# Batch six taken to its sorted rows inside the last step, and another order of the tail, in an attention and mixture-of-experts kernel

**Profiler page.** The page is one execution under the profiler, slowest core; times in us unless marked ns, Lnnn a source line. Parts: engine busy times, 40 slices in busy tenths (PEclk is TensorE's granted clock), DMA queues, the critical chain, the costliest instruction groups (busy, mean ns, idle before and its releaser), DMA issues.

```text
span 185.4 us, 4599 instructions
## 1 busy us (share of the span) xinstructions
PE 171.8 (93%) x1540; PEld 118.0 (64%) x1540; DVE 118.9 (64%) x419; ACT 87.4 (47%) x187; POOL 98.3 (53%) x136
## 2 busy tenths in 40 slices
PE   7899889899999999999998999999999988999980
PEld 2566665577677677668776666656764446677750
DVE  0394855366698798746766876822978885456541
ACT  2253356675655475475564464674120035535510
POOL 7456461500791598498396094183146004776782
PEclk9999999999999999999999999999999999999997
DMA  4899889999900001001001001001002145676310
GB/s 145 244 366 336 263 286 366 344 342 349 311 33 0 4 0 59 4 0 61 0 4 59 2 4 59 4 21 40 0 0 87 59 116 150 173 195 211 136 32 29
DMA packets 17048, 22.68 MB, mean 122 GB/s; under 512 B 3223, under 2 KB 10879, under 8 KB 17025
## 3 DMA queue, kind: packets, MB, share of 16 engines
q1 hardware_dynamic: 14496, 18.00, 31.1%
q0 software_dynamic: 1680, 3.71, 5.7%
q10 hardware_dynamic: 850, 0.68, 1.3%
HBM read 9.59 MB, written 13.71 MB: 126 GB/s over the span
## 4 chain that ended last, share of the span: by engine, by line
PE 68%; DVE 16%; issue 6%; POOL 4%; ACT 3%; POOLq 1%; DVEq 0%; ACTq 0%
PE bank L1050 8%; PE bank L1090 7%; PE bank L1020 7%; PE s_ps L1000 7%; PE bank L1141 5%; PE bank L981 4%; PE bank L1077 4%; PE s_ps L1149 3%; PE s_ps L1141 3%; DVE x_sb L852 3%; PE bank L1059 3%; PE bank L1118 3%; DVE smax L672 3%; POOL out_dram L451 2%; PE s_ps L1132 2%
## 5 line engine op out<-in xcount | busy, mean ns | idle before, releaser
L565 ACT ACTIVATE probs<-s_ps 77x512 f32<-77x512 f32 x64 | 32.7, 591 | 21.0 <-PE s_ps L1004 21.0
L672 DVE TENSOR_REDUCE smax<-bank 128x4 f32<-128x308 f32 x64 | 26.1, 470 | 15.4 <-PE bank L981 15.4
L451 POOL DMA_INDIRECT out_dram<-ys,xs x21 | 20.7, 986 | 17.8 <-DVE ys L831 13.4
L364 POOL TENSOR_TENSOR rstd<-mv,minus_half 128x2 f32<-128x2 f32 x8 | 5.8, 729 | 41.0 <-DVE xrow L713 41.0
L1000 PE MATMUL s_ps<-qT,kz 32*77 32x256 f32 x256 | 24.5, 389 | 0.6 <-ACT nmaxT L536 0.6
L435 POOL DMA_INDIRECT sorted_x<-xrow,row x14 | 14.4, 1025 | 6.3 <-DVE row L775 3.3
L1020 PE MATMUL bank<-probs,vaug 77*32 77x256 f32 x256 | 17.2, 385 | 0.0
L1050 PE MATMUL bank<-xnT,wq_sb 128*128 128x256 f32 x64 | 15.4, 384 | 1.2 <-DVE smax L672 0.8
L1141 PE MATMUL bank<-we_sb,xsT 128*128 x56 | 15.2, 394 | 1.3 <-DVE xsT L825 0.9
L1090 PE MATMUL bank<-wo_sb,attnT 128*128 128x256 f32 x64 | 15.8, 390 | 0.5 <-DVE smax L672 0.5
L1000 PEld LDWEIGHTS s_ps<-qT,kz 32*77 32x77 f32 x256 | 12.0, 141 | 5.8 <-issue 4.8
(11 more groups left out here) (149 smaller groups left out, 329.7 us busy)
## 6 DMA issues: line engine op xcount, KB each, us to landing
sorted_x<-zeros SPq DMA_DIRECT2D x11, 783.0 KB, 12.4
xs<-sorted_x SPq DMA_DIRECT2D x21, 130.5 KB, 2.3
x_sb<-in_x_dram SPq DMA_DIRECT2D x8, 256.0 KB, 7.7
we_sb<-in_L_ffn_expert_w_dram SPq DMA_DIRECT2D x15, 128.0 KB
we_less<-in_L_ffn_expert_w_dram SPq DMA_DIRECT2D x8, 128.0 KB
ctx_sb<-in_ctx_dram ACTq DMA_DIRECT2D x2, 231.0 KB
out_dram<-ys,xs POOLq DMA_INDIRECT x21, 2.9
wq_sb<-in_L_xattn_Wq_dram SPq DMA_DIRECT2D x1, 256.0 KB, 4.9
```

Source lines behind the costliest of these rows:

```text
L451: g.indirect_dma_start(out_rows[:, :], bass.IndirectOffsetOnAxis(ap=xs[n % RING][:, TOKEN:TOKEN + 1].bitcast(U32), axis=0), ys[n % RING][: ...
L565: a.activation(probs[:, n % U].rearrange("p r s -> p (r s)"), s_ps[r][0:SK, :], ACT.Exp).then_inc(S["exp"], 1)
L672: v.tensor_reduce(smax[:, i, 4 * r:4 * r + 4], bank_of["mx", b, k][:, 0:4 * SK].rearrange("p (h k) -> p h k", k=SK), AX_X, ALU.max).then_i ...
```

**Timings so far.**

| what the profile of before shows | us |
|---|---|
| TensorE busy / VectorE / ScalarE / GpSimd | 171.8 / 118.9 / 87.4 / 98.3 |
| last step: `pv` of batch 6 starts, scores of batch 7 start | 117.6, 118.6 |
| batch 6: `wo` starts, second moments done | 127.8, 131.7 |
| ranking of batch 6 on TensorE | 139.9 |
| dense units 0 to 6 start on TensorE | 140.0 |
| `row` of batch 6 (L775); `tile_list` ends (`exp_of`, L815) | 141.1, 144.9 |
| first sorted tile is multiplied on TensorE | 153.6 |
| first and last GpSimd store of a tile begin (one every 1.29) | 154.6, 181.3 |
| a load of a sorted tile, from issue to landing (median) | 2.3 |
| one of GpSimd's norms with ALU.subtract (L376, x12); with ALU.add (L358, x16) | 1.223; 0.592 |
| a reduction or an elementwise operation of routing on VectorE | 0.17 |

**Computes.**

```python
x = x + xattn(layernorm(x), ctx)          # 16 heads of 16, softmax over the 77 context rows, then Wo + bo
# and then, on xt = layernorm(x), all 2048 tokens:
logits = xt @ router_w + router_b         # 8 experts
probs = softmax(logits)
gate, idx = max(probs), argmax(probs)     # top-1
e_out = xt @ expert_w[idx] + expert_b[idx]
x = x + gate[:, None] * e_out
```

**Modification.** Inside the last step, batch 6 now goes on past its attention: its output projection, second norm, transposition and router logits stand between the scores and the weighted sums of batch 7 on TensorE, and batch 5's router, logits and ranking stand there too. VectorE gets that work in the same step, including the copy of batch 6's transposed rows (`x2T_dve`, which ScalarE made before). GpSimd scatters batch 5 before batch 6's counts are known. In `TAIL`, the ranking of batch 6 comes first, then batch 7's attention with 19 warm units, then sorted tiles, with batch 7's norm and logits between tiles 1 and 3, and dense units one by one between groups of two to four tiles; three dense units stand at the end. The mean is stored with its sign turned so that GpSimd's (and VectorE's) norm uses `ALU.add`. A row in `xrow`, `sorted_x` and `xs` grows from 261 to 264 floats.

```diff
--- before.py
+++ after.py
@@ -57,7 +57,7 @@
 
 
     LESS, FROM = P, (0, P + 1)
-    ONE, STD, MEAN, GATE, TOKEN, ROW = DM, DM + 1, DM + 2, DM + 3, DM + 4, DM + 5
+    ONE, STD, MEAN, GATE, TOKEN, ROW = DM, DM + 1, DM + 2, DM + 3, DM + 4, DM + 8
     EVEN = P - P // 8
     NOWHERE = 1 << 20
 
...
@@ -206,8 +206,10 @@
 
             m, f, k = step + MAXI, step + FRONT, step + BACK
             if step == L:
-                plan = [("pv", k, 1), ("S", L, 0), ("S", L, 1), ("oT", k, 0), ("oT", k, 1), ("S", L, 2), ("S", L, 3),
-                        ("pv", L, 0), ("aT", k, 0), ("pv", L, 1)]
+
+                plan = [("pv", E, 1), ("S", L, 0), ("oT", E, 0), ("oT", E, 1), ("S", L, 1), ("x2T", E - 1, 0),
+                        ("aT", E, 0), ("lg", E - 1, 0), ("wo", E, 0), ("rank", E - 1, 0), ("S", L, 2), ("S", L, 3),
+                        ("pv", L, 0), ("x2T", E, 0), ("lg", E, 0), ("pv", L, 1)]
             elif step == -FRONT:
                 plan = [("ctx", 0, 0), ("keys", 0, 0), ("xT", 0, 0), ("keys", 0, 1), ("q", 0, 0), ("ctx", 1, 0),
                         ("v", 0, 0), ("mx", 0, 0), ("xT", 1, 0), ("v", 1, 0), ("keys", 1, 0), ("keys", 1, 1)]
@@ -229,10 +231,10 @@
             return [("dense", n, 0) for n in range(n0, n1)]
 
 
-        TAIL = [("x2T", E - 1, 0), ("oT", L, 0), ("oT", L, 1), ("wo", E, 0), ("aT", L, 0), ("lg", E - 1, 0),
-                ("wo", L, 0), ("warm", 4, 0), ("rank", E - 1, 0), ("warm", 8, 0), ("x2T", E, 0), ("warm", 1, 0), ("x2T", L, 0),
-                ("lg", E, 0), ("lg", L, 0), ("warm", 3, 0), ("rank", E, 0), *dense(0, 6), *tiles(0, 11), *dense(6, 7),
-                *tiles(11, ST), *dense(7, U)]
+        TAIL = [("rank", E, 0), ("oT", L, 0), ("oT", L, 1), ("warm", 5, 0), ("aT", L, 0), ("warm", 2, 0), ("wo", L, 0),
+                ("warm", 12, 0), *tiles(0, 2), ("x2T", L, 0), *tiles(2, 3), ("lg", L, 0), *tiles(3, 5), *dense(0, 1),
+                *tiles(5, 7), *dense(1, 2), *tiles(7, 10), *dense(2, 3), *tiles(10, 13), *dense(3, 4),
+                *tiles(13, 17), *dense(4, 5), *tiles(17, ST), *dense(5, U)]
 
         def banks_of(j):
 
@@ -253,13 +255,20 @@
         bank_of |= {j: ring[n % len(ring)] for n, j in enumerate(rest_of)}
         before |= {j: (ahead + rest_of)[n] for n, j in enumerate(rest_of)}
 
+
+        def x2T_taken(b):
+
+            return (S["x2T_dve"], 1) if b == E else (S["x2T_sb"], b + 1 - (b > E))
+
         def freed_by(job):
 
             kind, b, k = job
             if kind == "lg":
                 return s_rt[b], 2
+            if kind == "x2T":
+                return x2T_taken(b)
             return {"mx": (S["smax"], T * RG * b + k + 1), "nm": (S["nm_sb"], b + 1), "wo": (S["x2"], b + 1),
-                    "x2T": (S["x2T_sb"], b + 1), "oT": (S["onorm"], T * b + k + 1),
+                    "oT": (S["onorm"], T * b + k + 1),
                     "aT": (S["aT_sb"], b + 1), "xT": (S["xT_sb"], b + 1), "q": (S["q_sb"], C * (b + 1)),
                     "v": (S["v_sb"], b + 1), "rank": (S["filled"], b + 1),
                     "pv": (S["pv_sb"], 2 * b + k + 1), "tile": (S["y_sb"], b + 1), "dense": (S["acc"], 2 * (b + 1)), "bvo": (S["bo2"], 1)}[kind]
@@ -374,7 +383,7 @@
                 pool.wait_ge(S["rstd2"], k + 1)
                 for i in range(T):
                     g.tensor_scalar(xrow[:, k, i, 0:DM], x_sb[:, k, i], mv2[:, k, i, 0:1], rstd2[:, k, i:i + 1],
-                                    ALU.subtract, ALU.mult).then_inc(S["xn2"], 1)
+                                    ALU.add, ALU.mult).then_inc(S["xn2"], 1)
                 deviation(k)
 
             g.memset(slot_of[:], 0.0).then_inc(S["slots"], 1)
@@ -391,6 +400,7 @@
                    allow_small_or_imprecise_dtypes=True).then_inc(S["ident"], 1)
             g.iota(xrow[:, :, :, TOKEN].bitcast(I32), pattern=[[SQ, B], [1, T]], base=0,
                    channel_multiplier=T).then_inc(S["token"], 1)
+            g.memset(xrow[:, :, :, TOKEN + 1:ROW], 0.0).then_inc(S["one"], 1)
             g.memset(xrow[:, :, :, ONE], 1.0).then_inc(S["one"], 1)
             g.memset(before_me[:], 1.0).then_inc(S["sort_c"], 1)
             g.memset(all_ones[:], 1.0).then_inc(S["sort_c"], 1)
@@ -428,7 +438,7 @@
                 pool.wait_ge(S["std"], b + 1)
                 if b == 0:
                     pool.wait_ge(S["token"], 1)
-                    pool.wait_ge(S["one"], 1)
+                    pool.wait_ge(S["one"], 2)
                 if b == GROUPS[group_of[b]][0]:
                     pool.wait_ge(s_zfill[group_of[b]], 16 * FILLS[group_of[b]])
                 for t in range(T * b, T * (b + 1)):
@@ -476,15 +486,13 @@
                         less_one(e)
                 for b in SCATTERS.get(step, ()):
                     scatter(b)
-            for kind, n, _ in TAIL:
-                if kind == "wo":
-                    spread2(n)
-                    if n == L:
-                        deviation(E)
-                elif kind == "rank":
-                    scatter(n)
-                elif kind == "tile":
-                    put(n)
+            spread2(E)
+            scatter(E - 1)
+            deviation(E)
+            scatter(E)
+            spread2(L)
+            for n in range(ST):
+                put(n)
 
         @block.scalar
         def _(act):
@@ -597,6 +605,8 @@
                         take_pv(b, c)
                     elif kind == "rank":
                         exp_logits(b)
+                    elif (kind, b) == ("x2T", E):
+                        continue
                     elif kind in take and (kind, c) != ("keys", 1):
                         take[kind](b)
                     if (kind, b) == ("ctx", 0):
@@ -619,7 +629,7 @@
                     take_x2T(n)
                 elif kind == "aT":
                     take_aT(n)
-                elif kind == "lg":
+                elif (kind, n) in (("rank", E), ("lg", L)):
                     exp_logits(n)
                 elif kind == "tile":
                     if n == 0:
@@ -710,7 +720,15 @@
                 dve.wait_ge(S["x2"], b + 1)
                 moments(b, x_sb[:, b], stats2, mv2, "2")
                 v.tensor_scalar(mv2[:, b, :, 1], mv2[:, b, :, 1], EPS, None, ALU.add)
-                v.tensor_copy(xrow[:, b, :, MEAN], mv2[:, b, :, 0]).then_inc(S["var2"], 1)
+                v.tensor_copy(xrow[:, b, :, MEAN], mv2[:, b, :, 0])
+                v.tensor_scalar(mv2[:, b, :, 0], mv2[:, b, :, 0], -1.0, None, ALU.mult).then_inc(S["var2"], 1)
+
+            def take_x2T(b):
+
+                dve.wait_ge(S["x2T"], b + 1)
+                dve.wait_ge(S["lg_ps"], b - 1)
+                v.tensor_copy(xn2T[:, :, b % 2, :],
+                              bank_of["x2T", b, 0][:].rearrange("p (c s) -> p c s", c=C)).then_inc(S["x2T_dve"], 1)
 
             def route(b):
 
@@ -894,6 +912,13 @@
                 if valid(f + 2):
                     first_moments(f + 2)
                 if step == L:
+                    route(E - 1)
+                    residual(E)
+                    ranked(E - 1)
+                    gates(E - 1)
+                    norm2(E)
+                    rows(E - 1)
+                    take_x2T(E)
                     continue
                 if valid(k - 1):
                     if k == 1:
@@ -913,26 +938,21 @@
                     if k - 1 == GROUPS[g][-1]:
                         tile_list(g)
 
-            divide(L)
-            residual(E)
-            route(E - 1)
-            residual(L)
-            norm2(E)
-            norm2(L)
-            ranked(E - 1)
-            gates(E - 1)
-            rows(E - 1)
             route(E)
             ranked(E)
             gates(E)
             rows(E)
+            divide(L)
             tile_list(NG - 1)
-            route(L)
-            gates(L)
-            shares(L)
+            residual(L)
+            norm2(L)
             for kind, n, i in TAIL:
                 if kind == "dense":
                     take_dense(n)
+                elif kind == "lg":
+                    route(L)
+                    gates(L)
+                    shares(L)
                 elif kind == "tile":
                     if n + 1 < ST and n % 2 == 0:
                         take_xsT(n + 1)
@@ -1093,7 +1113,7 @@
                 elif kind == "x2T":
                     pe.wait_ge(S["xn2"], T * (b + 1))
                     if b == 0:
-                        pe.wait_ge(S["one"], 1)
+                        pe.wait_ge(S["one"], 2)
                     for c in range(C):
                         for i in range(T):
                             last = transpose(dst[:, c * SQ + i * P:c * SQ + (i + 1) * P],
@@ -1112,7 +1132,7 @@
                 else:
                     if b == 0:
                         pe.wait_ge(S["wr_b"], 16)
-                    pe.wait_ge(S["x2T_sb"], b + 1)
+                    pe.wait_ge(*x2T_taken(b))
                     for i in range(T):
                         for c in range(C):
```

(2 more changed lines are left out.)

**After the run.** The kernel now needs 2.2% more time.

The changed kernel takes 191.56 us (median of 4; 191.05 to 192.97), against 187.64 us before in the same sitting: a ratio of 1.0217, with a 95% interval of 1.0153 to 1.0282. The forecast was 188.0 us, range 185.6 to 190.4, so it lies outside. The profiled span grew from 185.4 to 189.1 us.

The account below looks back on a forecast made before the run. TensorE's tiles and dense units were to bound the end once tile 0 arrives: 142.5 + 0.4 + 38.7 = 181.6 us. Span 186.0, 0.6 above before, with 0.4 given back: 188.0 us predicted, range 185.6 to 190.4.

Parts of the forecast that it names:

- what bounds the tail: Kernel's tail: GpSimd's 27 us of stores no longer set the end; TensorE's 38.7 us of tiles and dense units do.
- which way the time goes: Whole kernel: span 0.6 us above before, 0.4 given back; faster 0.35, within half a per cent 0.28, slower 0.37.
- when tile 0 is there: Tail: the first sorted tile's load, behind batch six's chain and the tile list, done at 142.5 us.
- the division and the tile list: Ahead of tile 0: batch seven's division 1.3 us and the tile list 3.75, leading to 139.9 us.
- the block itself: TensorE's tail: 21 tiles, 8 dense units and 1.6 us for batch seven's transposition and logits, 38.7 us together.
- the price of a tile: TensorE's tail: a sorted tile costs about 1.1 us, entered as 21 x 1.11.
- the end: Behind TensorE's end at 181.6 us: additions, store and a closing 1.2 us make a span of 186.0.
- 0.4 us given back for GpSimd's faster norm: GpSimd's norm falls from 1.22 to about 0.6 us a piece; TensorE was held by it once, for 0.5.

**Why the prediction was wrong, and what was right in it.**

**Main cause.** At the end of the kernel TensorE has 21 tiles of sorted rows to multiply and 8 dense units (batch seven's tokens times all eight experts, 1.72 us each), together some 37 us. They run as one block, nearly without gaps, and the change makes this block start later. Before, six dense units were ready at 140.0 us and filled the wait for the sorted rows; TensorE ended at 180.3. Now the block starts with the first sorted tile (tile 0) at 145.3, behind warm units, and TensorE ends at 185.9, 5.6 us later. The span grew by 3.7 of them, because before GpSimd's stores ended last, with TensorE's chain over some 1.9 us sooner. The start of the block, TensorE's end and the time in six versions:

| version | block starts | TensorE ends | ended last | time, us |
|---|---|---|---|---|
| before | 140.0 | 180.3 | GpSimd's stores | 187.7 |
| before, with the norm by addition and wider rows | 139.8 | 181.1 | GpSimd's stores | 188.7 |
| changed, with 16 warm units in the last step's gaps | 143.7 | 184.5 | TensorE's chain | 190.3 |
| changed | 145.3 | 185.9 | TensorE's chain | 191.6 |
| changed, batch seven served before the tile list | 148.8 | 187.0 | GpSimd's stores | 193.9 |
| before, with the new order of the tail | 149.3 | 188.6 | TensorE's chain | 194.5 |

From start to end it is 38 to 41 us in each. The span ended 4.1 us behind the start of GpSimd's last store where that ended last, and 2.1 to 2.2 us behind the issue of SyncE's last store in the other three. The dense units show the same thing from the other side: left out, they bring TensorE's end 11.7 us sooner in the changed kernel and 2.9 us sooner in the kernel before, where most of them stood in the wait. The times fell by 8.0 us (191.56 to 183.54) and 1.2 us (187.94 to 186.75); both kernels then ended with GpSimd's stores, so the 1.2 is no measure of the wait alone.

**Right: what bounds the tail, and which way the time goes.** The prediction said that GpSimd's stores, which ended last before, would stop mattering, and that TensorE's tiles and units would set the end because nothing but warm units fills the wait for the first rows. Both happened. It gave slower the largest chance, but only 0.37, and named 0.3 us where 3.9 came.

**Wrong in size: when tile 0 is there.** The prediction's term was 142.5 us and it was 145.3. Three things make up the 2.8 us. The output projection of batch six ended at 127.7, not 126.5: the plan took all of TensorE's times at full clock, but behind the waits of 121 to 124 us the granted clock was 0.50, and the projection took 2.84 us instead of 1.99. From there to the end of the tile list another 1.0 us was lost, nearly all of it ahead of batch six's logits: from the end of the moments (129.8) to the end of the logits (134.0) it took 4.2 us where the plan had 3.6. This is a chain of short steps handed from engine to engine, in which TensorE waited 0.7 us for the norm and 0.9 us for VectorE's copy; the division and the tile list behind it took what they were put at. And from the tile list (142.1) to the first rows it took 3.2 us, not 2.6: SyncE first reads registers, and issues its load at 143.1.

The clock has a price from a run: with 16 warm units in the gaps it stayed at 1.00 and the kernel took 190.27 us, 1.3 less than the changed kernel (1.8 less by the ratios to the before run beside each). So the clock is a third to a half of the loss of 3.9 us. The Trainium skill, "TensorE: Matmul & The Clock Gate", section "Part 1: The HAM clock gate (the "warmup" mystery)", says that a gate lets through either half or all of the array's pulses, 1.2 or 2.4 GHz, by how busy the engine has been. The trace agrees, with 0.50 granted from 126 to 128 us behind a stretch with waits.

**Wrong in size: the block itself.** It was put at 38.7 us and 0.4 for the first tile; it took 40.6. The loads of the sorted tiles come some 1.1 us apart, and TensorE waited for the next two of them for 0.6 and 0.4 us, and twice 0.2 us for a copied tile. Before, the units had given the loads a lead. That the price of a tile fitted was partly luck: 1.1 us came in part from counting 11 tiles between 153.6 and 165.5 us, which are 10 and took 1.20 each; the changed kernel's take 1.09. The prediction also counted seven units in the wait of before, which are six.

**Wrong in the other direction: the end.** I added 1.2 us behind the last store's landing, read off the stores of GpSimd. Behind SyncE's store there is no such time: additions from 185.95, the store issued at 186.98, 2.1 us more, and the span ends at 189.1. This hid 1.2 of the 4.3 us by which TensorE's end was missed.

**Not borne out in the time: 0.4 us given back for GpSimd's faster norm.** With the norm and the wider rows alone the kernel took 188.73 us, a ratio of 1.0046 (1.0018 to 1.0073), so this part costs time instead of giving some. GpSimd's operation fell from 1.22 to 0.55 us. The steps may have gained: the first weighted sum of the last step starts at 117.6, 118.1 and 118.3 us in three profiles with the subtraction and at 117.2 to 117.6 in five with the addition, which is 0.6 us in the mean, from one profile each. The tail lost more than that, at its first tiles, and the reason stays open; whether the same happens inside the changed kernel isn't shown.

**Which part of the change costs.** The new order of the tail alone costs 6.6 us (194.53): sorted rows that come at 149 cannot be waited for with warm units. The rest of the change, batch six moved forward above all, brings them four us sooner and gives about 3 us of that back. But it also takes away the filler: batch seven, served second, has its first unit ready only at 148.8 us even when it is put ahead of the tile list (193.91 us), and the tile list is then 8 us later, so that GpSimd's stores end last again. The two parts lose 3.9 us together. Whether some third order lets batch seven's units be ready early and batch six's rows as well was not tried, nor batch six moved forward with the old order of the tail.

**What to carry to other kernels.**

Find the block of work that runs nearly without gaps to the end, and ask of a new order first when that block can start, not when its most urgent item is ready. Work that doesn't depend on a long chain is worth most as filler ahead of that chain; a warm unit in its place holds the clock and does no work that has to be done. Leaving a piece of work out shows what it costs only down to the next chain: look at its own engine's end as well as at the time. When a chain of short, dependent steps gets TensorE to itself, cost it with a hand-over at each step and with the lower clock.

**What the runs showed of the hardware that was not expected.**

TensorE's granted clock fell to 0.50 at 126 us, after a stretch in which it was idle for only 1.6 us in two pieces (0.5 and 1.1) and busy for 0.92 us of the 2 from 122 on; 16 warm units of 0.2 us each in that and the following gaps kept it at 1.00. In that run it stayed at 1.00 also from 142 to 144 us, where TensorE was idle for 0.95 us, so one such wait by itself did not lower it.

On GpSimd, the same `tensor_scalar` on 128x256 floats takes 1.226 us with ALU.subtract and 0.553 us with ALU.add as its first operation (medians of 12). The rows it writes are 261 floats apart in the first case and 264 in the second; but the kernel before has the same operation with ALU.add on another tile too, at 0.558 us (median of 16), so it is the operation. On VectorE the same step takes 0.41 us with either.

Leaving 13.8 us of matmuls out of the kernel before gave 1.2 us only. TensorE ended 2.9 us sooner: six of the eight units stood in a wait, and without them the granted clock was 0.50 when the sorted tiles began. And GpSimd's stores, which ended last with and without the units, began only 0.6 us sooner.
